# First product by pairs of units: both high runs, then both low runs, with a unit's high weights renewed behind its high run

## The chip, the cores and the metric

The kernel runs on one core of one Trainium2 chip. The metric is device time in microseconds of one execution; the runs of the kernel before are told by their median. A profile comes from one further execution, which has a time of its own.

## What is computed

A batch of 8 sequences of 256 tokens, 1024 features each, picks one of 16 weight matrices (1024 x 1024) per sequence. Each sequence is multiplied by its matrix (the first product). The result's features are permuted, cut into 16 heads of 64, and each head goes through its own small network: 64 to 256 (the second product), an exact gelu, 256 to 64 (the third). The features are put back in their old order and the input is added.

```
w = weight[adapter_ids]
t = einsum('bsi,boi->bso', x, w)
t = t[:, perm] in heads (b, h, d)
t = einsum('bhd,hdm->bhm', t, up)
t = gelu(t, approximate=False)
t = einsum('bhm,hmd->bhd', t, down)
out = x + t[:, argsort(perm)]
```

## The kernel before, in words

Everything is float32 at the border. For the first and second product each operand is split in a high part, a copy rounded to the type that TensorE multiplies fast (`fp32r`), and a low part, what the rounding left. ScalarE makes the high parts, VectorE subtracts to get the low parts. A product is then high weights by high and low input, plus low weights by high input.

**Units.** The first product has 32 units (`NL`): 8 sequences by 4 blocks of 256 output features. Unit g belongs to sequence g // 4. It has a high run of 16 matmuls of 512 columns (L577: two halves of 128 output features, 8 slices of the inner dimension, high and low input side by side in `x_pair`) and a low run of 16 matmuls of 256 columns (L583). Its output stands in one of 4 PSUM buffers (`y_bank`). VectorE adds the two column halves into `y_out` (`y_sum`, L462, one instruction per half), and ScalarE's queue sends that to DRAM (`y_park`, L344), where GpSimd gathers it again by permuted rows. Units 0 and 1 are done in pieces as their data arrive (`first_lora_piece`), and units 2 to 31 by `lora_unit`.

**Buffers.** Raw weights have 4 places (`WRAW`), the high and the low weights 2 each (`WS`), so `w_hi` of unit g overwrites that of g - 2. The input has 2 places, `y_out` 4. Raw weights are loaded from SP's queue (`load_w`, L214), unit g's as soon as the low half of g - 4 is made.

**Order.** Each engine's instructions stand in the order in which they are written; nothing is planned at run time. For each g, VectorE's loop does: at g = 2, 6, 10, ... first `x_low` (L442) of the next sequence, then `y_sum(g)`, then `w_low(g + 2)` (L433, two halves). At g = 16 and 17 it adds an `up_low` (L448), and at odd g from 17 on a `t_low` (L454). ScalarE's loop does: `x_high` (L333) at g = 2, 6, ..., then

```
if PAIR <= g < NL - 2 and g % LPB < 3:
    w_high(g + 2)
y_park(g)
if PAIR <= g < NL - 2 and g % LPB == 3:
    w_high(g + 2)
```

and then `up_high` (L338) and `t_high` (L351) at the places that answer to VectorE's. `w_high` (L327, two halves of 128 x 1024) waits for its load and, through `lora_done`, for the end of the low run of the unit two back. `w_low_half` waits for its `w_hi` half. TensorE does the units one after the other, each high run and then its low run; the high run waits for the bank, for the low input at the first unit of a sequence, and for each half of the high weights.

After unit 31 come four groups of the second and third product (`up_unit`, `down_unit`): 8 units each, with gelu on ScalarE. The first group's four banks are those of units 28 to 31, so they wait for those units' `y_sum`; `t_high(7)` follows `y_park(30)` on ScalarE, and VectorE's `t_low(7)` stands between `y_sum(30)` and `y_sum(31)`.

Of the kernel before, what the change touches and what calls it, by code (L numbers as in the profile page):

```python
# [19 lines left out]
OT = OU // P  # L20
LPB = D // OU
# [7 lines left out]
NL = B * LPB  # L29
# [20 lines left out]
WRAW, WS, XS = 4, 2, 2  # L50
YS, TG, SS, HS, XR = 4, 16, 8, 8, 10

PAIR, BANKS = 2, 4
# [20 lines left out]
def build(nc, x_cols, x_rows, x_late, w, up, down, perm, ids, out_rows):  # L74
# [3 lines left out]
    with ctx:  # L78
# [6 lines left out]
        def sem(name):  # L85
            return ctx.enter_context(nc.semaphore(name))
# [19 lines left out]
        with ExitStack() as first_product:  # L106
            x_pair = first_product.enter_context(nc.sbuf_tensor("x_pair", [P, XS, KT, 2, S], F32R))
            w_hi = first_product.enter_context(nc.sbuf_tensor("w_hi", [P, WS, KT, OU], F32R))
# [39 lines left out]
        up_hi_done = sem("up_hi_done")  # L148
        up_lo_done = sem("up_lo_done")
        first_half_done = sem("first_half_done")  # L150
        lora_done = sem("lora_done")
        y_summed = sem("y_summed")
        t_hi_done = sem("t_hi_done")
# [15 lines left out]
        def y_bank(g, o):  # L169
            return ps[g % BANKS][:, o, :].rearrange("p (c s) -> p c s", c=2)  # L170
# [21 lines left out]
        def w_landed(g):  # L192

            return 16 * (g // WRAW + (g % WRAW > PAIR))
# [116 lines left out]
        def _(act):  # L311
# [9 lines left out]

            def w_high(g):
                act.wait_ge(w_in[g % WRAW], w_landed(g))
                act.wait_ge(lora_done, OT * (g - WS + 1))
                for n in range(2):
                    k = slice(n * HALF, (n + 1) * HALF)
                    nc.scalar.activation(w_hi[:, g % WS, k, :], w_raw[:, g % WRAW, k, :], ACT.Copy).then_inc(w_hi_done, 1)  # L327
# [35 lines left out]
            for n in range(X_BY_ACT):  # L363
                k = slice(*FIRST[n])
# [22 lines left out]
            for n in range(2):  # L387
                third_w_high(n)
            w_high(PAIR + 1)

            for g in range(NL - 1):
                if g % LPB == 2 and g // LPB + 1 < B:
                    x_high(g // LPB + 1)
# [5 lines that stand above are left out]
                if g in UP_UNITS:  # L399
                    up_high(UP_UNITS.index(g))  # L400
                if g >= T_FROM and g % 2 == 1:
                    t_high((g - T_FROM) // 2)
# [26 lines left out]
        def _(dve):  # L429
            def w_low_half(g, n):  # L430
                k = slice(n * HALF, (n + 1) * HALF)
                dve.wait_ge(w_hi_done, 2 * (g - PAIR) + n + 1)
                nc.vector.tensor_tensor(w_lo[:, g % WS, k, :], w_raw[:, g % WRAW, k, :],  # L433
                                        w_hi[:, g % WS, k, :].bitcast(F32), ALU.subtract).then_inc(w_lo_done, 1)

            def w_low(g):
                for n in range(2):
                    w_low_half(g, n)
# [101 lines left out]
        def _(pe):  # L540
# [5 lines left out]
            def first_lora_piece(g, n):  # L546
                ks = range(*FIRST[n])
                pe.wait_ge(first_x_lo, n + 1)
                pe.wait_ge(first_w_hi[g], n + 1)
                for o in range(OT):  # L550
                    col = slice(o * P, (o + 1) * P)
                    for k in ks:
                        nc.tensor.matmul(y_bank(g, o), w_hi[:, g, k, col], x_pair[:, 0, k, :, :], start=(k == 0), stop=False)  # L553
                pe.wait_ge(first_w_lo[g], n + 1)
                for o in range(OT):
                    col = slice(o * P, (o + 1) * P)
                    for k in ks:
                        last = nc.tensor.matmul(y_bank(g, o)[:, 0, :], w_lo[:, g, k, col], x_hi[:, 0, k, :], start=False, stop=(k == KT - 1))  # L558
                    if n == PIECES - 1:
                        last.then_inc(lora_done, 1)  # L560
                if g == 0 and n == HALF_PIECE:
                    last.then_inc(first_half_done, 1)

            def lora_unit(g):
                b, ws = g // LPB, g % WS
                xs = b % XS
                if g % LPB == 0:
                    pe.wait_ge(x_lo_done, b)

                if g >= BANKS:  # L570
                    pe.wait_ge(y_summed, OT * (g - BANKS + 1))
                for o in range(OT):
                    col = slice(o * P, (o + 1) * P)
                    for k in range(KT):
                        if o == 0 and k % HALF == 0:
                            pe.wait_ge(w_hi_done, 2 * (g - PAIR) + k // HALF + 1)
                        nc.tensor.matmul(y_bank(g, o), w_hi[:, ws, k, col], x_pair[:, xs, k, :, :], start=(k == 0), stop=False)  # L577
                for o in range(OT):
                    col = slice(o * P, (o + 1) * P)
                    for k in range(KT):  # L580
                        if o == 0 and k % HALF == 0:
                            pe.wait_ge(w_lo_done, 2 * (g - PAIR) + k // HALF + 1)
                        last = nc.tensor.matmul(y_bank(g, o)[:, 0, :], w_lo[:, ws, k, col], x_hi[:, xs, k, :], start=False, stop=(k == KT - 1))  # L583
                    last.then_inc(lora_done, 1)
# [55 lines left out]
            for n in range(PIECES):  # L640
                for g in range(PAIR):
                    first_lora_piece(g, n)
            for g in range(PAIR, NL):
                lora_unit(g)
            for j in range(GROUPS):
                for f in range(GROUP * j, GROUP * (j + 1)):
                    up_unit(f)
# [37 lines left out]
```

## Time and profile before

| | |
|---|---|
| median of 3 runs | 291.27 us (291.27 to 292.23) |
| the profiled execution | 290.98 us |
| its span, first to last instruction | 289.2 us |
| TensorE busy | 284.2 us, 98% |
| VectorE, ScalarE, GpSimd busy | 198.9, 161.6, 96.1 us |
| granted TensorE clock, mean | 1.0 |
| first product from unit 2 on, in the span | 18.30 to 185.29 us |

The span is what the trace covers; the profiled execution's time is 1.8 us longer, for what lies around it. Busy times of different engines overlap. Matmuls are pipelined and their ends are modelled: a matmul of 512 columns has 389 ns in its row, while the next one starts some 230 ns after it. PE is TensorE's multiplying, PEld its weight loading, DVE is VectorE, ACT ScalarE, POOL GpSimd, SP the engine that issues loads; an engine's name with a q is its queue. L577 is line 577 of the kernel.

### The profile page before, as it was taken

What the parts mean: (1) busy time and instruction counts of PE and PEld (TensorE: products, weight loads), DVE (VectorE), ACT (ScalarE), POOL (GpSimd) and SP (SyncE); (2) the same over time, 40 slices, a digit from 0 to 9 for tenths busy, and PEclk for the clock granted to TensorE, in tenths of its full rate; (3) what the DMA queues carried; (4) which work ended last, traced back from release to release, by engine and by line L of the source; (5) the groups of instructions that cost most, each with busy time, mean ns of one, the idle gap of its engine ahead of it and who ended that gap; (6) DMA issues with size and microseconds to landing.
All of it is one profiled execution on the core that took longest, in us unless ns stands there. A gap on an engine that the chain in (4) does not pass through costs nothing.

```text
span 289.2 us, 4341 instructions
## 1 busy us (share of the span) xinstructions
PE 284.2 (98%) x1694; PEld 216.8 (75%) x1694; DVE 198.9 (69%) x227; ACT 161.6 (56%) x179; POOL 96.1 (33%) x96
## 2 busy tenths in 40 slices
PE   8999999999999999999999999999999999999994
PEld 7889888888988988888898898883376358338531
DVE  3699778669669689788778787362954675395333
ACT  5655454355245258338328333399579939948920
POOL 2000000048770003740000244075677773362054
PEclk9999999999999999999999999999999999999999
DMA  6999998899999998999898487565357743132033
GB/s 209 352 421 424 418 387 307 300 382 402 412 413 411 412 411 301 328 404 392 287 288 295 149 254 241 197 166 166 147 166 206 212 180 145 65 119 109 2 145 145
DMA packets 23796, 77.87 MB, mean 269 GB/s; under 512 B 2785, under 2 KB 11361, under 8 KB 18913
## 3 DMA queue, kind: packets, MB, share of 16 engines
q1 hardware_dynamic: 7056, 43.39, 39.3%
q0 software_dynamic: 7584, 25.18, 25.2%
q10 hardware_dynamic: 9136, 9.05, 9.0%
q8 instruction: 13, 0.21, 0.3%
q14 instruction: 7, 0.05, 0.1%
HBM read 60.82 MB, written 16.78 MB: 268 GB/s over the span
## 4 chain that ended last, share of the span: by engine, by line
PE 98%; POOL 1%; DVE 0%; issue 0%; POOLq 0%; DVEq 0%
PE ps L577 38%; PE ps L583 20%; PE ps L635 19%; PE ps L611 5%; PE ps L614 5%; PE ps L617 5%; PE ps L553 3%; PE ps L544 2%; PE ps L558 1%; POOL out_rows L287 1%; DVE w_raw L476 0%; DVE rows L491 0%; POOLq L307 0%; DVEq L475 0%
## 5 line engine op out<-in xcount | busy, mean ns | idle before, releaser
L577 PE MATMUL ps<-x_pair,w_hi 128*128 128x512 f32 x480 | 114.5, 391 | 0.0
L327 ACT ACTIVATE w_hi<-w_raw 128x1024 fp32r<-128x1024 f32 x58 | 58.3, 1053 | 81.6 <-PE ps L583 46.4
L577 PEld LDWEIGHTS ps<-x_pair,w_hi 128*128 128x128 f32 x480 | 88.2, 188 | 17.1
L433 DVE TENSOR_TENSOR w_lo<-w_raw,w_hi 128x1024 fp32r<-128x1024 f32 x60 | 71.0, 1223 | 17.5 <-ACT w_hi L327 16.8
L269 POOL DMA_INDIRECT t_raw<-y_rows,idx x32 | 36.5, 1141 | 98.9 <-DMA y_rows<-y_out 82.5
L583 PEld LDWEIGHTS ps<-x_pair,w_lo 128*128 128x128 f32 x480 | 61.5, 191 | 2.3
L583 PE MATMUL ps<-x_pair,w_lo 128*128 128x256 f32 x480 | 62.3, 283 | 0.0
L356 ACT ACTIVATE hidden<-ps 128x1024 f32<-128x1024 f32 x48 | 47.0, 1024 | 21.7 <-PE ps L617 20.1
L635 PE MATMUL ps<-hidden,down_sb 128*64 128x512 f32 (+1 forms) x264 | 55.8, 581 | 0.0
L462 DVE TENSOR_REDUCE y_out<-ps 128x256 f32<-128x512 f32 x64 | 42.6, 687 | 14.7 <-PE ps L583 14.5
L635 PEld LDWEIGHTS ps<-hidden,down_sb 128*64 128x64 f32 x264 | 18.6, 137 | 35.5 <-issue 29.4
L467 DVE COPY hidden<-ps 128x1024 f32<-128x1024 f32 x16 | 19.6, 1224 | 15.9 <-PE ps L617 15.9
L287 POOL DMA_INDIRECT out_rows<-w_raw,idx x16 | 16.4, 1024 | 28.7 <-DVE w_raw L476 28.4
L611 PE MATMUL ps<-t_hi,up_hi 64*128 64x512 f32 x128 | 25.4, 393 | 0.0
L614 PE MATMUL ps<-t_lo,up_hi 64*128 64x512 f32 x128 | 25.0, 387 | 0.0
L617 PE MATMUL ps<-t_hi,up_lo 64*128 64x512 f32 x128 | 24.9, 386 | 0.0
L282 POOL DMA_INDIRECT w_raw<-x_late,idx x8 | 7.9, 992 | 46.0 <-DVE w_lo L433 44.8
L476 DVE TENSOR_TENSOR w_raw<-ps,w_raw 128x512 f32<-128x512 f32 (+1 forms) x17 | 11.2, 658 | 16.1 <-PE ps L635 16.1
L454 DVE TENSOR_TENSOR t_lo<-t_raw,t_hi 128x512 fp32r<-128x512 f32 x32 | 21.0, 685 | 1.1 <-ACT t_hi L351 1.1
L287 POOL DMA_INDIRECT out_rows<-rows,idx x16 | 17.5, 1093 | 8.9 <-DVE rows L476 6.2
L351 ACT ACTIVATE t_hi<-t_raw 128x512 fp32r<-128x512 f32 x32 | 17.7, 632 | 4.1 <-DVE y_out L462 4.1
L476 DVE TENSOR_TENSOR rows<-ps,rows 128x512 f32<-128x512 f32 x16 | 11.0, 688 | 12.0 <-PE ps L635 11.8
(29 smaller groups left out, 158.3 us busy)
## 6 DMA issues: line engine op xcount, KB each, us to landing
w_raw<-w SPq DMA_DIRECT2D x29, 1024.0 KB, 8.3
y_rows<-y_out ACTq DMA_DIRECT2D x32, 256.0 KB, 9.3
x_raw<-x_cols SPq DMA_DIRECT2D x7, 1024.0 KB, 8.1
w_raw<-w SPq DMA_DIRECT2D x4, 256.0 KB, 4.4
w_raw<-w SPq DMA_DIRECT2D x2, 512.0 KB, 7.4
t_raw<-up SPq DMA_DIRECT2D x1, 1024.0 KB, 7.5
down_sb<-down SPq DMA_DIRECT2D x1, 1024.0 KB, 13.1
w_raw<-w SPq DMA_DIRECT2D x2, 384.0 KB, 6.3
```

The lines of the kernel that those rows point to most:

```text
L269: nc.gpsimd.indirect_dma_start(t_raw[:, f % TG, :], None, y_rows[0:D * (chunk + 1), :], rows_of(f)).then_inc(t_in[f % TG], 16)
L287: nc.gpsimd.indirect_dma_start(out_rows, rows_of(f), row_place(f), None).then_inc(written, 16)
L327: nc.scalar.activation(w_hi[:, g % WS, k, :], w_raw[:, g % WRAW, k, :], ACT.Copy).then_inc(w_hi_done, 1)
L356: nc.scalar.activation(place, up_banks(h)[:, :, :], ACT.Gelu).then_inc(gelu_done, 1)
L433: nc.vector.tensor_tensor(w_lo[:, g % WS, k, :], w_raw[:, g % WRAW, k, :], w_hi[:, g % WS, k, :].bitcast(F32), ALU.subtract).then_inc(w_lo ...
L462: nc.vector.tensor_reduce(y_out[:, g % YS, o, :], y_bank(g, o).rearrange("p c s -> p s c"), mybir.AxisListType.X, ALU.add).then_inc(y_summ ...
L577: nc.tensor.matmul(y_bank(g, o), w_hi[:, ws, k, col], x_pair[:, xs, k, :, :], start=(k == 0), stop=False)
L583: last = nc.tensor.matmul(y_bank(g, o)[:, 0, :], w_lo[:, ws, k, col], x_hi[:, xs, k, :], start=False, stop=(k == KT - 1))
L611: nc.tensor.matmul(acc[:, i, :], up_hi[own, f % FU, col], t_hi[own, ts, :], start=True, stop=False)
L614: nc.tensor.matmul(acc[:, i, :], up_hi[own, f % FU, col], t_lo[own, f % TG, :], start=False, stop=False)
L617: last = nc.tensor.matmul(acc[:, i, :], up_lo[own, f % FU, col], t_hi[own, ts, :], start=False, stop=True)
L635: last = nc.tensor.matmul(acc[h * DH:(h + 1) * DH, :], down_sb[:, 2 * (f % FU) + h, m, :], hidden[:, f % HS, m, h, tok], start=(m == 0), s ...
```

## The change

TensorE takes units 2 to 31 by pairs: the high run of g, the high run of g + 1, the low run of g, the low run of g + 1. `lora_unit` is cut into `lora_high` and `lora_low`. Each high run's last matmul adds one to a new semaphore, `w_hi_read`. From unit 4 on `w_high(g)` waits for that (the high run of g - 2) in place of the low run of g - 2, and each low half now itself waits for the low run of g - 2, whose `w_lo` it overwrites. The orders on ScalarE, VectorE, GpSimd and SP stay as they are.

```diff
--- before.py
+++ after.py
@@ -148,6 +148,7 @@
         up_hi_done = sem("up_hi_done")
         up_lo_done = sem("up_lo_done")
         first_half_done = sem("first_half_done")
+        w_hi_read = sem("w_hi_read")
         lora_done = sem("lora_done")
         y_summed = sem("y_summed")
         t_hi_done = sem("t_hi_done")
@@ -321,7 +322,10 @@
 
             def w_high(g):
                 act.wait_ge(w_in[g % WRAW], w_landed(g))
-                act.wait_ge(lora_done, OT * (g - WS + 1))
+                if g < PAIR + WS:
+                    act.wait_ge(lora_done, OT * (g - WS + 1))
+                else:
+                    act.wait_ge(w_hi_read, g - WS - PAIR + 1)
                 for n in range(2):
                     k = slice(n * HALF, (n + 1) * HALF)
                     nc.scalar.activation(w_hi[:, g % WS, k, :], w_raw[:, g % WRAW, k, :], ACT.Copy).then_inc(w_hi_done, 1)
@@ -430,6 +434,7 @@
             def w_low_half(g, n):
                 k = slice(n * HALF, (n + 1) * HALF)
                 dve.wait_ge(w_hi_done, 2 * (g - PAIR) + n + 1)
+                dve.wait_ge(lora_done, OT * (g - WS + 1))
                 nc.vector.tensor_tensor(w_lo[:, g % WS, k, :], w_raw[:, g % WRAW, k, :],
                                         w_hi[:, g % WS, k, :].bitcast(F32), ALU.subtract).then_inc(w_lo_done, 1)
 
@@ -561,7 +566,7 @@
                 if g == 0 and n == HALF_PIECE:
                     last.then_inc(first_half_done, 1)
 
-            def lora_unit(g):
+            def lora_high(g):
                 b, ws = g // LPB, g % WS
                 xs = b % XS
                 if g % LPB == 0:
@@ -574,7 +579,11 @@
                     for k in range(KT):
                         if o == 0 and k % HALF == 0:
                             pe.wait_ge(w_hi_done, 2 * (g - PAIR) + k // HALF + 1)
-                        nc.tensor.matmul(y_bank(g, o), w_hi[:, ws, k, col], x_pair[:, xs, k, :, :], start=(k == 0), stop=False)
+                        last = nc.tensor.matmul(y_bank(g, o), w_hi[:, ws, k, col], x_pair[:, xs, k, :, :], start=(k == 0), stop=False)
+                last.then_inc(w_hi_read, 1)
+
+            def lora_low(g):
+                ws, xs = g % WS, g // LPB % XS
                 for o in range(OT):
                     col = slice(o * P, (o + 1) * P)
                     for k in range(KT):
@@ -640,8 +649,11 @@
             for n in range(PIECES):
                 for g in range(PAIR):
                     first_lora_piece(g, n)
-            for g in range(PAIR, NL):
-                lora_unit(g)
+            for g in range(PAIR, NL, 2):
+                lora_high(g)
+                lora_high(g + 1)
+                lora_low(g)
+                lora_low(g + 1)
             for j in range(GROUPS):
                 for f in range(GROUP * j, GROUP * (j + 1)):
                     up_unit(f)
```

## Rows read from the trace of the kernel before

**Rows 1.** The page, part 1: busy us (share of the span) x instructions of each engine.
```profile
PE 284.2 (98%) x1694; PEld 216.8 (75%) x1694; DVE 198.9 (69%) x227; ACT 161.6 (56%) x179; POOL 96.1 (33%) x96
```

**Rows 2.** The chain that ended last, in order of time: start, us, what.
```profile
18.30 3.65 PE ps L577 x16
...
183.39 1.91 PE ps L583 x16
```

**Rows 3.** The waits: who waited for whom, us in total, times, longest.
```profile
ACT w_hi L327 <- PE ps L583: 46.4, 20, 3.6
...
ACT w_hi L327 <- DVE y_out L462: 33.7, 7, 5.2
...
SPq L214 <- DVE w_lo L433: 81.4, 20, 5.1
```

**Rows 4.** TensorE's timeline around unit 17: start, us, engine line op.
```profile
101.64 1.55 PE L577 MATMUL ps<-x_pair,w_hi 128*128 128x512 f32 x6
...
103.02 2.43 PE L577 MATMUL ps<-x_pair,w_hi 128*128 128x512 f32 x10
...
105.29 2.08 PE L583 MATMUL ps<-x_pair,w_lo 128*128 128x256 f32 x16
```

**Rows 5.** The timeline where unit 17's high run starts.
```profile
101.64 0.63 PE L577 MATMUL ps<-x_pair,w_hi 128*128 128x512 f32 x2
...
101.84 0.69 DVE L462 TENSOR_REDUCE y_out<-ps 128x256 f32<-128x512 f32 x1 [0.20 <-PE ps L583]
```

**Rows 6.** The timeline of VectorE behind unit 2's low run.
```profile
25.78 1.28 DVE L462 TENSOR_REDUCE y_out<-ps 128x256 f32<-128x512 f32 x2
...
26.98 2.35 DVE L433 TENSOR_TENSOR w_lo<-w_raw,w_hi 128x1024 fp32r<-128x1024 f32 x2
...
29.24 1.28 DVE L462 TENSOR_REDUCE y_out<-ps 128x256 f32<-128x512 f32 x2
```

**Rows 7.** The timelines of VectorE and ScalarE behind unit 15's low run.
```profile
96.27 0.69 DVE L462 TENSOR_REDUCE y_out<-ps 128x256 f32<-128x512 f32 x1 [0.20 <-PE ps L583]
...
96.99 0.37 ACTq L344 DMA_DIRECT2D y_rows<-y_out  x1
...
97.46 2.01 ACT L327 ACTIVATE w_hi<-w_raw 128x1024 fp32r<-128x1024 f32 x2 [4.69 <-DVE y_out L462]
```

**Rows 8.** The timeline of the first pieces.
```profile
6.57 0.42 ACT L375 ACTIVATE w_hi<-w_raw 128x256 fp32r<-128x256 f32 x1 [0.57 <-DMA w_raw<-w]
...
7.10 0.30 PEld L553 LDWEIGHTS ps<-x_pair,w_hi 128*128 128x128 f32 x2
...
7.13 0.70 PE L553 MATMUL ps<-x_pair,w_hi 128*128 128x512 f32 x2
```

**Rows 9.** The timeline behind unit 17's high run.
```profile
109.38 1.04 ACT L338 ACTIVATE up_hi<-t_raw 128x1024 fp32r<-128x1024 f32 x1
...
110.84 1.22 DVE L448 TENSOR_TENSOR up_lo<-t_raw,up_hi 128x1024 fp32r<-128x1024 f32 x1
...
110.84 1.90 ACT L333 ACTIVATE x_pair<-x_raw 128x2048 fp32r<-128x2048 f32 x1
...
111.97 0.69 DVE L454 TENSOR_TENSOR t_lo<-t_raw,t_hi 128x512 fp32r<-128x512 f32 x1
...
112.78 2.29 DVE L442 TENSOR_TENSOR x_pair<-x_raw,x_pair 128x2048 fp32r<-128x2048 f32 x1
...
114.99 1.28 DVE L462 TENSOR_REDUCE y_out<-ps 128x256 f32<-128x512 f32 x2
```

**Rows 10.** The line of the weight loads, L214.
```profile
DMA to landing us min/median/max: 4.9/8.3/11.9
```

**Rows 11.** The timeline at the start of the second product.
```profile
180.91 0.63 ACT L351 ACTIVATE t_hi<-t_raw 128x512 fp32r<-128x512 f32 x1 [4.12 <-DVE y_out L462]
...
185.22 0.50 PE L611 MATMUL ps<-t_hi,up_hi 64*128 64x512 f32 x2
...
187.17 0.19 PEld L611 LDWEIGHTS ps<-t_hi,up_hi 64*128 64x128 f32 x2
```

## Prediction

> **What bounds the kernel now.** I read the busy shares first: TensorE is busy for 98% of the span [rows 1]. A busy TensorE is not yet a bound, because the ends of its matmuls are modelled, so the chain of waits comes next. From unit 2, whose high run starts at 18.30, to the end of unit 31 at 185.29 (183.39 + 1.91, rounded), the chain is nothing but TensorE: high run, low run, high run, with no other engine between them [rows 2]. 166.99 us over 30 units is 5.567 us a unit, and 3.65 + 1.91 makes 5.56. So no unit of the first product waits for anything. A change here can gain only by closer matmuls, and loses whatever wait it lets in. The view of waits then says who is near to being late. The high conversion (L327) was released 20 times by the end of a low run, and 7 times by VectorE's sum of the output [rows 3]. The 7 are units 5, 9, 13, 17, 21, 25, 29: ScalarE's loop converts unit g + 2 and then parks unit g, but at g = 3, 7, ..., 27 it parks first. The diff leaves that order as it is.
>
> **Closer matmuls: the gain.** A high run's first six matmuls take 1.55 us, so their five gaps are (1.55 - 0.40) / 5 = 230 ns; ten late ones take 2.43, a gap of (2.43 - 0.39) / 9 = 226.7 ns; a low run's gap is (2.08 - 0.28) / 15 = 120 ns [rows 4]. Sixteen of each at the settled gaps make 16 x 0.2267 + 16 x 0.120 = 5.547, so one change from high to low and back costs 5.567 - 5.547 = 0.02 us. There were 30 of them and there will be 15: 15 x 0.02 = -0.3 us. Bounds: nothing, or -0.6 if the settling went wholly. I take -0.3.
>
> **The added waits on VectorE.** Each low half now also waits for the low run two units back. The sum of that unit stands earlier in VectorE's queue and waits for the same count, so the wait never blocks. As an extra step it costs between nothing and 0.13 us (what is left of the 0.50 us between a sum's end and the conversion behind the park, when the park's 0.37 is taken off, next paragraph); behind it stand the sums. I take nothing, and keep 2 x 0.13 a site for the range.
>
> **The moved wait on ScalarE.** The new wait is met at the end of a high run, but ScalarE must have got there. Let q = 4, 8, ..., 28, T the start of q's high run, and follow the conversion of q + 1, which stands behind the park of q - 1, so behind VectorE's sum of q - 1. In the new order unit q's and q + 1's high runs stand together, so q + 1 needs its weights at T + 3.65 (before: T + 5.57). The low runs of q - 2 and q - 1 stand just ahead of T.
> Low run q - 2 ends where low run q - 1 starts, T - 1.91; the sum's second half starts 0.20 after the next run's start (101.84 against 101.64) [rows 5]: T - 1.71. Two sums take 1.20 from start to next start, two low halves 2.26 (25.78, 26.98, 29.24) [rows 6]. So: half a sum, 0.60: T - 1.11, VectorE begins the two low halves of q, which its order puts before the sum of q - 1; T + 1.15, the sum of q - 1, whose inputs are long there; 1.28 later, T + 2.43, it ends. From a sum's end (96.27 + 0.69) to the conversion behind the park (97.46) are 0.50 us [rows 7]: T + 2.93. The conversion of the first half lasts 1.06 (half of the 2.01 pair and its tail): T + 3.99. Where a starved TensorE waited for such a conversion, it loaded weights 0.11 and multiplied 0.14 after its end (6.57 + 0.42, then 7.10 and 7.13), and the first two matmuls took 0.70 [rows 8] instead of 0.63 [rows 5]. So unit q + 1 starts at T + 4.13, 0.48 late, and pays 0.07 for the restart: **0.55 us**. The second half is there at T + 4.95 + 0.14 = 5.09, against 4.13 + 0.07 + 4 x 0.23 = 5.12: no second stop. The matmuls behind the stalled ones, the low runs of q, are ready by then and can't help, since they come later in TensorE's order.
> The Trainium skill, in "TensorE: Matmul & The Clock Gate", section "Step-by-step: what each phase is for", says that only weight loads are pulled ahead and matmuls stay in program order. No run here has yet shown TensorE in such a gap; by that rule the stop is paid whole, and without it the time would be that of the second rival.
> The same page, section "Back-to-back issue gap", gives N / 2.4 + 2.5 ns, 216 ns for 512 columns, while the trace has 227 to 230 [rows 4]. By the page a high run would last 3.45, q + 1 would be due 0.2 earlier, and seven stops would add 1.4 us to my sum; the measured run decides.
> **The other site is q = 20.** At units 16 and 17 VectorE also does the two up_low, and the first t_low. With T of unit 18: second sum half of 16 at -1.71, low 18 at -1.11, up_low 1.15, sum 17 at 2.28 (up_low to the next start 111.97 - 110.84 = 1.13 [rows 9]), low 19 at 3.48, up_low 5.74, t_low 6.87, x_low for the next batch 7.47. Its x_high is in time: sum 17 ends 3.56, ScalarE comes free 0.50 later at 4.06, up_high and t_high take 1.46 (109.38 to 110.84), x_high 1.90: 7.42. x_low takes 2.21 to the next start (112.78 to 114.99) [rows 9]: sum 18 at 9.68 instead of 8.44, low 20 at 10.88, sum 19 at 13.14 to 14.42, conversion of 21 at 14.92, its matmuls at 16.12. They are due at 11.11 + 3.65 = 14.76: 1.36 late, 1.43 with the restart. At the other q, with T' for the start of q - 2, x_high begins 0.50 behind the sum of q - 3, at T' + 2.93 (0.5 more where a t_high stands before it), so x_low at T' + 4.87 or 5.4, and the next sum may start at 7.1 or 7.6. Its input is there at 11.11 - 1.91 - 0.96 + 0.20 = 8.44: 0.8 us of cover, and a VectorE later by more than that pays.
> Sites: 6 x 0.55 + 1.43 = **+4.73 us**. The other conversions stand behind no sum of the unit just finished: that of q + 3 starts behind the sum of q, 0.5 before its pair begins, and has its first half 3 us before it is due; those of even units are done 1.6 us (q = 20) to 4 us ahead.
>
> **What else moves.** A load waits on SP's queue for the low halves that free its buffer (L214, 81.4 us of waiting already [rows 3]). At q = 4 these begin at 26.98 and are done by 29.3, T being 18.30 + 2 x 5.567 = 29.4 on the chain; now they end at T + 1.2 for q and, behind the late conversion, T + 6.4 for q + 1. So loads go out 1.3 to some 3 us later, while q + 5 is due at T + 22.2 + 3.65: less 2.0 for its conversion and 6.4, a lead of 17.5, where the longest landing was 11.9 [rows 10]. 5.6 us to spare: I take nothing. The end: sum 30 now ends 1.02 before the second product starts (185.22), t_high(7) begins 0.50 later and lasts 0.63, t_low(7) begins at +0.14 and stands ahead of sum 31, which ends at 0.14 + 0.60 + 1.28 = 2.02. The second product's fourth bank wants it at 187.17 - 185.22 = 1.95 [rows 11]. With the hand-over about 0.1 lost. GpSimd's gathers wait for the same parks of odd units, as early as before but for the stops.
>
> **Sum.** 4.73 - 0.3 + 0.1 = +4.5 on the profiled execution's 290.98: 295.5. The median of the runs is 0.29 above that, 291.27; I forecast 295.7.
>
> **Rivals.**
> *More than the chain.* The cover of 0.8 us in front of x_low is eaten, by slower VectorE steps or the added waits, and each site costs what q = 20 does: 7 x 1.43 = 10.0 instead of 4.7 us, 301.0. For it: four chained steps in front of x_low, each 0.03 to 0.06 slower in some rows. Against: that makes some 0.3, not 0.8.
> *Not slower: the conversion is in time or the gap is filled.* Decides if VectorE's and ScalarE's steps from low run to conversion are 0.48 us shorter than rows of the old order, or if TensorE goes on with products that are ready. Then -0.3 + 0.1: 290.8 (291.1 against the median). Against: every step is a row, and the order on ScalarE is fixed.
> *Loads come late.* It decides from a landing of 17.5 us on; each microsecond above stops TensorE once per such load. Three loads 1 us over are +3, 298.7. For it: a landing of 11.9 happened with loads sent out early, and later ones crowd. Against: 5.6 us of spare.
> *The pair order gives more.* Settling goes wholly and the site costs are hidden: -0.6, 290.4 to 290.7; still within 0.5%.
>
> **How the numbers follow.** Forecast 62% (294.2 to 297.6: 0.3 either way for the gain, 0 to 1.8 for the added waits, and 1.0 below if each site is 0.15 shorter); more than the chain 12%; late loads 8%; not slower 13%; more gain 5%. Half of the last goes to faster, as I may miss a gain. A measurement of this kernel tells 0.5%, about 1.5 us, from no change: faster 0.03, same 0.15, slower 0.82. The range runs from 292.9, a third of the forecast loss, to 299.0, which takes in the late loads and the lower part of the first rival.
>
> **What would show it.** Right: the chain of waits of the new kernel has VectorE and ScalarE pieces at seven places, a unit = 5, 9, ... 29 starting its high run about 0.5 late, unit 21 about 1.4; the waits view lists weight loads of the high line waiting for ScalarE 7 times; between them a pair takes 11.11 us. Wrong: a TensorE chain without breaks; a stop at units of even number or at a low run; conversions released by a DMA.

## The result and the profile after

| | before | after |
|---|---|---|
| median of 8 runs | 291.27 us (290.89 to 292.23) | 296.33 us (295.69 to 296.50) |
| ratio | | 1.0166, 95% interval 1.0153 to 1.0179 |
| span of the profiled execution | 289.2 us | 294.9 us |
| TensorE busy | 284.2 us, 98% | 285.7 us, 97% |
| granted TensorE clock, mean | 1.000 | 0.997 |
| chain that ended last, TensorE's share | 98% | 81% |

The change makes the kernel 1.7% slower. The forecast was 295.7 with a range of 292.9 to 299.0. (Among the timings that accompany the last three experiments, one run of the kernel before took 410.40 us at a granted clock of 0.659; it is left out of every ratio and median here.) The granted clock was 1.00 all through the first product of the changed kernel, so the loss is not one of clock. The first sight of it is the last line of the table: other engines now stand in the chain. Where the first product began and ended, and how long four units take, the chain shows in order of time (start, us, what):

```profile
19.09 7.28 PE ps L582 x32
...
41.92 7.28 PE ps L582 x32
...
64.75 7.28 PE ps L582 x32
...
190.95 0.43 PE ps L620 x2
```

L582 is the high run (L577 before), L592 the low run, L620 the second product. From unit 2 to the second product are 190.95 - 19.09 = 171.86 us, against 185.29 - 18.30 = 166.99 before [rows 2]: +4.87. Two pairs take 64.75 - 41.92 = 22.83, before 4 x 5.567 = 22.27. What follows the first product takes 103.9 us to the end of the span in both. So the loss lies in the first product, all but some 0.2 us of it: the medians are 5.06 apart, and the 0.19 between 5.06 and 4.87 stay open. (The two profiled executions are 5.7 apart, since the one of the changed kernel began unit 2 0.8 us later, with its first data. In the nine profiled executions of this case, of nine kernels, unit 2 begins anywhere between 18.1 and 18.9.)

The same view between 86 and 126 us, over one ordinary site (q = 16, the run from 87.62 being units 14 and 15) and the one at q = 20:

```profile
87.62 7.28 PE ps L582 x32
94.90 1.93 PE ps L592 x16
...
97.46 0.38 DVE w_lo L438
...
99.73 1.29 DVE y_out L467 x2
...
101.04 0.37 ACTq L348
...
101.51 1.07 ACT w_hi L331
102.57 0.14 issue
102.71 3.91 PE ps L582 x16
...
110.45 7.28 PE ps L582 x32
117.73 3.83 PE ps L592 x32
...
125.25 1.06 ACT w_hi L331
```

A pair without a stop is one TensorE piece of 7.28 and one of 3.83. At units 16 and 17 the piece of 32 is broken: the chain leaves TensorE at the end of a low run of 16 (unit 14's), goes through VectorE's low halves of unit 16 (L438), the sum of unit 15 (L467), the park's issue on ScalarE's queue (L348) and the conversion (L331), and comes back 0.14 after that for the high run of 17. At unit 21 ScalarE's conversion at 125.25 is again what TensorE waits for. Nothing of the chain is a DMA here.

VectorE's timeline around T = 98.57, the start of unit 16's high run, shows each step of the forecast:

```profile
92.35 2.29 DVE L447 TENSOR_TENSOR x_pair<-x_raw,x_pair 128x2048 fp32r<-128x2048 f32 x1 [0.19 <-ACT x_pair L337]
95.96 0.69 DVE L467 TENSOR_REDUCE y_out<-ps 128x256 f32<-128x512 f32 x1 [1.32 <-PE ps L592]
...
97.46 2.35 DVE L438 TENSOR_TENSOR w_lo<-w_raw,w_hi 128x1024 fp32r<-128x1024 f32 x2
99.73 1.28 DVE L467 TENSOR_REDUCE y_out<-ps 128x256 f32<-128x512 f32 x2
```

Low 16 begins at T - 1.11, the sum of 15 at T + 1.16, and x_low, which is done at 94.64, leaves VectorE idle for 1.32 before the sum of 14 is due. And TensorE's own:

```profile
98.57 3.82 PE L582 MATMUL ps<-x_pair,w_hi 128*128 128x512 f32 x16
102.71 3.91 PE L582 MATMUL ps<-x_pair,w_hi 128*128 128x512 f32 x16 [0.33 <-ACT w_hi L331]
106.46 0.76 PE L592 MATMUL ps<-x_pair,w_lo 128*128 128x256 f32 x5
```

The high run of 17 starts at T + 4.14; T + 4.13 was worked out. It then takes 106.46 - 102.71 = 3.75 to the next run, while the second 16 of an unbroken 32 take 7.28 - 3.65 = 3.63: the restart costs 0.12 (at unit 21 0.10). Its first two matmuls take 0.70, as in the first pieces [rows 8], where two in a row take 0.63 [rows 5]:

```profile
102.71 0.70 PE L582 MATMUL ps<-x_pair,w_hi 128*128 128x512 f32 x2 [0.33 <-ACT w_hi L331]
```

That is 0.07 of the 0.12. The rest lies in the matmuls right behind them, whose starts are 229 to 240 ns apart before they settle at 227.

The waits of the changed kernel (who waited for whom, us in total, times, longest) count the stops and show too little time for them:

```profile
PEld ps L582 <- issue: 6.0, 7, 1.6
...
PE ps L582 <- ACT w_hi L331: 3.2, 7, 1.2
...
ACT w_hi L331 <- DMA w_raw<-w: 2.9, 2, 1.9
```

Seven stops, as said. But the 3.2 us count only from a modelled end: a matmul's row lasts 389 ns while the next one is due after 227 [rows 4], so each stop shows 0.16 too little, and the restart isn't in it at all. The weight loads' own seven waits are put down to "issue", where the prediction had looked for ScalarE as their releaser. The price is read from the period. The kernel without stops below takes 11.114 us a pair, so an ordinary site costs 22.83 - 2 x 11.114 = 0.60 (0.64 at q = 12), and q = 20, whose two pairs take 23.72, costs 1.49. The seven make 5.16, which is the 4.87 lost and the 0.29 gained.

### The profile page after: what moved, and what is told of

It reads as the page before. It is cut to its first block, busy times and chain, and to the rows that moved or that the text cites. A ratio compares the mean times of both kernels' runs of the same rounds, so it can differ in the third digit from the quotient of the medians.

```text
span 294.9 us, 4401 instructions
## 1 busy us (share of the span) xinstructions
PE 285.7 (97%) x1694; PEld 215.8 (73%) x1694; DVE 196.8 (67%) x227; ACT 160.8 (55%) x179; POOL 99.7 (34%) x96
## 4 chain that ended last, share of the span: by engine, by line
PE 81%; issue 5%; DVE 4%; ACT 3%; DMA 2%; SPq 1%; ACTq 1%; POOL 1%; DVEq 0%; POOLq 0%
PE ps L582 30%; PE ps L644 18%; PE ps L592 16%; PE ps L620 5%; PE ps L623 5%; PE ps L626 5%; DVE y_out L467 3%; ACT w_hi L331 3%; DMA w_raw<-w 2%; DVE w_lo L438 1%; PE ps L558 1%; SPq L228 1%; ACTq L348 1%; POOL out_rows L288 1%; PE ps L563 1%
## 5 line engine op out<-in xcount | busy, mean ns | idle before, releaser
L582 PE MATMUL ps<-x_pair,w_hi 128*128 128x512 f32 x480 | 113.6, 391 | 3.2 <-ACT w_hi L331 3.2
L582 PEld LDWEIGHTS ps<-x_pair,w_hi 128*128 128x128 f32 x480 | 88.3, 188 | 23.9 <-issue 6.0
L331 ACT ACTIVATE w_hi<-w_raw 128x1024 fp32r<-128x1024 f32 x58 | 57.6, 1048 | 73.2 <-DVE y_out L467 64.7
L438 DVE TENSOR_TENSOR w_lo<-w_raw,w_hi 128x1024 fp32r<-128x1024 f32 x60 | 70.6, 1218 | 12.0 <-ACT w_hi L331 11.2
L270 POOL DMA_INDIRECT t_raw<-y_rows,idx x32 | 38.6, 1206 | 101.0 <-DMA y_rows<-y_out 85.6
L467 DVE TENSOR_REDUCE y_out<-ps 128x256 f32<-128x512 f32 x64 | 42.3, 686 | 29.4 <-PE ps L592 29.4
L592 PEld LDWEIGHTS ps<-x_pair,w_lo 128*128 128x128 f32 x480 | 59.6, 192 | 1.2
L592 PE MATMUL ps<-x_pair,w_lo 128*128 128x256 f32 x480 | 59.9, 283 | 0.0
L360 ACT ACTIVATE hidden<-ps 128x1024 f32<-128x1024 f32 x48 | 46.9, 1024 | 18.1 <-PE ps L626 16.4
L620 PE MATMUL ps<-t_hi,up_hi 64*128 64x512 f32 x128 | 25.4, 393 | 0.0
L283 POOL DMA_INDIRECT w_raw<-x_late,idx x8 | 8.6, 1078 | 45.8 <-DVE w_lo L438 44.6
L288 POOL DMA_INDIRECT out_rows<-rows,idx x16 | 17.5, 1093 | 8.9 <-DVE rows L481 6.2
```

The costliest lines, as they stand in the source:

```text
L270: nc.gpsimd.indirect_dma_start(t_raw[:, f % TG, :], None, y_rows[0:D * (chunk + 1), :], rows_of(f)).then_inc(t_in[f % TG], 16)
L288: nc.gpsimd.indirect_dma_start(out_rows, rows_of(f), row_place(f), None).then_inc(written, 16)
L360: nc.scalar.activation(place, up_banks(h)[:, :, :], ACT.Gelu).then_inc(gelu_done, 1)
L467: nc.vector.tensor_reduce(y_out[:, g % YS, o, :], y_bank(g, o).rearrange("p c s -> p s c"), mybir.AxisListType.X, ALU.add).then_inc(y_summ ...
L582: last = nc.tensor.matmul(y_bank(g, o), w_hi[:, ws, k, col], x_pair[:, xs, k, :, :], start=(k == 0), stop=False)
L620: nc.tensor.matmul(acc[:, i, :], up_hi[own, f % FU, col], t_hi[own, ts, :], start=True, stop=False)
```

## Experiments

Each is an edit of the changed kernel, and was timed beside the kernel before on the same chip (medians of before: 291.13 in the first four, 291.34 in the last three).

**The conversion always first.** ScalarE's order alone:

```diff
-                if PAIR <= g < NL - 2 and g % LPB < 3:
+                if PAIR <= g < NL - 2:
                     w_high(g + 2)
                 y_park(g)
-                if PAIR <= g < NL - 2 and g % LPB == 3:
-                    w_high(g + 2)
```

> The pair order with one change on ScalarE: at every unit the conversion of g + 2 stands ahead of the park of g, also at g = 3, 7, ..., 27. Theory (the stop comes from the conversion of q + 1 standing behind the park, and so the sum, of q - 1): that conversion now starts about T - 0.5, its first half is there by T + 0.7, due at T + 3.65: no stop at any of the seven sites, first product 30 units in 166.7 us (5.557 a unit against 5.567 before), time 296.3 - 5.2 = 291.1. Rival A (VectorE has too much to do in a pair): stops stay, at low runs or at unit 21, 1.5 us or more in all, 292.6 or more. Rival B (the new wait for a high run is what makes the conversion late): no change, 296.3.

Measured 290.92 us, ratio to before 0.9990 (0.9977 to 1.0003): all stops are gone. TensorE's timeline at q = 16 has no break, and the chain runs from 18.48 to 181.35 + 3.83 = 185.18, 166.70 us, 0.29 less than before.

```profile
96.11 7.44 PE L580 MATMUL ps<-x_pair,w_hi 128*128 128x512 f32 x32
```

```profile
18.48 7.28 PE ps L580 x32
...
181.35 3.83 PE ps L590 x32
```

ScalarE's timeline shows why: the conversion of 17 (95.59) stands behind the park of 14 and starts 0.52 before T = 96.11; half of it is done 3.1 us before it is due.

```profile
95.59 2.01 ACT L331 ACTIVATE w_hi<-w_raw 128x1024 fp32r<-128x1024 f32 x2 [3.84 <-DVE y_out L465]
```

Rivals A and B fall: neither VectorE's work in a pair nor the new wait costs TensorE anything that shows once that one order is turned.

**The sum first.** The other link of the chain, VectorE's order; a conversion then also waits for the low halves that read its place before:

```diff
-                y_sum(g)
+                if g % LPB != 3:
+                    y_sum(g)
+                if g % LPB == 2:
+                    y_sum(g + 1)
                 if 0 < g < NL - 2:
                     w_low(g + 2)
...
                     act.wait_ge(w_hi_read, g - WS - PAIR + 1)
+                    act.wait_ge(w_lo_done, 2 * (g - WS - PAIR + 1))
```

> The pair order with ScalarE's order as changed, but VectorE sums unit q - 1 ahead of the low halves of q (at the seven sites, and at the last pair), and each conversion also waits for the low halves of the unit whose place it takes. Theory: the sum of q - 1 then ends at T + 0.20 + 0.69 = T + 0.89, the conversion starts at T + 1.4 and TensorE could have it at T + 2.6, due at T + 3.65: no stop, 291.1; the low halves of q come 2 us later and are due 7 us later. So either order is enough. Rival A (the park on ScalarE costs it, whatever VectorE does): stops stay at 0.6, 296.3. Rival C (VectorE's backlog only moves): unit 21 keeps a stop of about 1, 292 to 292.5.

Measured 291.11 us, ratio 0.9996 (0.9983 to 1.0010): no stop either, so it takes both orders to make one. At five of the seven sites the sum of q - 1 is where the expectation put it, its second half at T + 0.20. At q = 20, behind VectorE's extra work for units 16 and 17, it ends at T + 1.06 and not at T + 0.89. At q = 16 the step was not as I had it (T = 96.40):

```profile
96.40 7.44 PE L586 MATMUL ps<-x_pair,w_hi 128*128 128x512 f32 x32
96.64 1.29 DVE L468 TENSOR_REDUCE y_out<-ps 128x256 f32<-128x512 f32 x2 [1.27 <-DMA y_rows<-y_out]
...
98.45 3.91 ACT L332 ACTIVATE w_hi<-w_raw 128x1024 fp32r<-128x1024 f32 x4 [6.34 <-DVE y_out L468]
```

The sum of 15 starts at T + 0.24 and is one piece of two, released by a DMA, the landing of the park that frees its place in `y_out`; so the conversion starts at T + 2.05 and not at T + 1.4, and its half is there 0.4 us before it is due. This is the one sum of the execution that waited for a park (1.3 us): sums this early come near a second limit, which shows in the waits of neither kernel.

**The old wait.** The pair order without the renewal behind the high run:

```diff
-                if g < PAIR + WS:
-                    act.wait_ge(lora_done, OT * (g - WS + 1))
-                else:
-                    act.wait_ge(w_hi_read, g - WS - PAIR + 1)
+                act.wait_ge(lora_done, OT * (g - WS + 1))
```

> The pair order alone: the conversion of g waits for the low run of g - 2, as in the kernel before, and not for the high run. Theory: the conversion of q can start only at T - 1.65 and is done at T + 0.4, so VectorE's low halves of q begin at T - 0.55 in place of T - 1.11 and the sum, the park and the conversion of q + 1 follow 0.55 later: stops of about 1.15 in place of 0.60 at six sites, little at unit 21, where VectorE is later anyway: 296.3 + 3.3 = 299.6. Rival B (the renewal behind the high run changes nothing, since ScalarE's order sets all): 296.3. Rival D (renewal behind the high run is what stops TensorE): below 296.

Measured 299.93 us, ratio 1.0311 (1.0295 to 1.0327). The timeline at q = 16, T = 99.47:

```profile
97.81 1.06 ACT L328 ACTIVATE w_hi<-w_raw 128x1024 fp32r<-128x1024 f32 x1 [4.04 <-PE ps L589]
...
98.90 2.36 DVE L435 TENSOR_TENSOR w_lo<-w_raw,w_hi 128x1024 fp32r<-128x1024 f32 x2 [0.46 <-ACT w_hi L328]
...
99.47 3.81 PE L579 MATMUL ps<-x_pair,w_hi 128*128 128x512 f32 x16
101.18 1.28 DVE L464 TENSOR_REDUCE y_out<-ps 128x256 f32<-128x512 f32 x2
...
102.96 2.01 ACT L328 ACTIVATE w_hi<-w_raw 128x1024 fp32r<-128x1024 f32 x2 [3.14 <-DVE y_out L464]
...
104.16 3.91 PE L579 MATMUL ps<-x_pair,w_hi 128*128 128x512 f32 x16 [0.88 <-ACT w_hi L328]
```

Conversion of 16 at T - 1.66, low 16 at T - 0.57 in place of T - 1.11, sum at T + 1.71, conversion of 17 at T + 3.49, its matmuls at T + 4.69: the stop is 1.04 and not 0.49. So with the pair order the change's second half, the renewal behind the high run, is worth 3.6 us (299.93 - 296.33), and the loss comes with the pair order. One part of the expectation missed: unit 21 was to gain little, but its stop grew by 0.55 like the others. VectorE's timeline shows it starting two units earlier, at unit 18 (T = 111.74):

```profile
110.02 0.69 DVE L464 TENSOR_REDUCE y_out<-ps 128x256 f32<-128x512 f32 x1 [0.20 <-PE ps L589]
111.17 2.36 DVE L435 TENSOR_TENSOR w_lo<-w_raw,w_hi 128x1024 fp32r<-128x1024 f32 x2 [0.46 <-ACT w_hi L328]
```

Low 18 waits until T - 0.57 for its conversion; from there VectorE is without a gap up to the sum of 19, so the whole row of its steps is 0.55 late.

**No added wait.** The low halves without their new wait:

```diff
                 dve.wait_ge(w_hi_done, 2 * (g - PAIR) + n + 1)
-                dve.wait_ge(lora_done, OT * (g - WS + 1))
```

> The pair order without the added wait in the low halves (the sum that stands ahead in VectorE's queue waits for the same count). Theory: the wait is always met and costs nothing on the chain: 296.3, within 0.2. Rival (the forecast's upper bound, 0.13 for each of two halves at seven sites): 294.5.

Measured 296.16 us, 0.17 below the changed kernel's median and inside its runs. In the chain two pairs take 64.26 - 41.45 = 22.81, against 22.83 with the wait: it costs nothing that shows.

```profile
41.45 7.28 PE ps L581 x32
...
64.26 7.28 PE ps L581 x32
```

**The park first twice as often.** ScalarE's order alone again, the other way: the park stands first at every odd unit.

```diff
-                if PAIR <= g < NL - 2 and g % LPB < 3:
+                if PAIR <= g < NL - 2 and g % 2 == 0:
                     w_high(g + 2)
                 y_park(g)
-                if PAIR <= g < NL - 2 and g % LPB == 3:
+                if PAIR <= g < NL - 2 and g % 2 == 1:
                     w_high(g + 2)
```

> The pair order with the park ahead of the conversion at every odd unit, not only at g = 3, 7, ..., 27: also at g = 5, 9, ..., 29, so units 7, 11, ..., 31 get the late conversion too. Theory: the same chain stands in front of them (sum, two low halves, sum, park, conversion), so six more stops of 0.6, and one at unit 19 of (4.06 + 1.06 + 0.14 - 3.65) + 0.1 = 1.7, as the first up_low stands in its chain; unit 21 gets up to 0.4 more, since x_high stands behind the later conversion: 296.3 + 3.6 + 1.7 + 0.3 = 301.9. Rival (the seven stops belong to those units for another reason: the batch's new input at q, its load, or x_low): no new stops, 296.3.

Measured 302.08 us, ratio 1.0362 (1.0345 to 1.0378). The waits count 14 stops where there were 7, in pairs that bring no new input:

```profile
PE ps L582 <- ACT w_hi L331: 7.0, 14, 1.5
```

The one at unit 19, in the chain, has the up_low in it that the forecast put there, between the low halves of 18 and the sum of 17 (unit 18's T = 111.87: the two sums from 114.24, conversion at T + 4.07, matmuls at T + 5.27, 4.06 and 5.26 expected):

```profile
113.02 1.22 DVE up_lo L453
114.24 1.21 DVE y_out L467 x2
...
115.94 1.06 ACT w_hi L331
...
117.14 3.92 PE ps L582 x16
```

**The low run between.** TensorE's order, in the seven pairs alone:

```diff
                 lora_high(g)
-                lora_high(g + 1)
-                lora_low(g)
+                if g % LPB == 0:
+                    lora_low(g)
+                    lora_high(g + 1)
+                else:
+                    lora_high(g + 1)
+                    lora_low(g)
                 lora_low(g + 1)
```

> The changed kernel, but TensorE does the low run of q (ready since T + 1.2) between the high runs of q and q + 1 in the seven pairs that have the late conversion; eight pairs stay as changed, and ScalarE and VectorE are left alone. Theory (TensorE stands still with work that is ready behind the waiting matmul): q + 1 is now due at T + 5.57, its conversion is there at T + 4.14, at unit 21 at 5.05: no stop; 0.02 x 8 = 0.16 us under the kernel before, 291.0. Rival (a late conversion costs its lateness wherever it stands, or the chain moves with the order): stops stay, 294 to 296.

Measured 291.31 us, ratio 0.9997 (0.9988 to 1.0007). The conversion is as late as in the changed kernel: unit 16's high run begins at 96.24, and the conversion of 17 2.93 after that.

```profile
99.17 3.90 ACT L331 ACTIVATE w_hi<-w_raw 128x1024 fp32r<-128x1024 f32 x4 [8.13 <-DVE y_out L467]
```

But the low run of q now stands in front of the high run that needs it, and the chain is all TensorE (on the chain q = 16 starts at 96.40, a modelled end):

```profile
85.29 7.28 PE ps L582 x32
92.57 3.83 PE ps L592 x32
96.40 3.65 PE ps L582 x16
100.06 1.91 PE ps L592 x16
101.97 3.65 PE ps L582 x16
105.62 1.91 PE ps L592 x16
107.53 7.28 PE ps L582 x32
```

So in the changed kernel TensorE stands still with work that is ready. In "TensorE: Matmul & The Clock Gate", section "Step-by-step: what each phase is for", the Trainium skill has matmuls in program order, only weight loads being pulled ahead; these runs agree: low 16's halves were there at 99.81 in the changed kernel (97.46 + 2.35), TensorE stood still from 102.22 (98.57 + 3.65) to 102.71 without touching them, and the same products in front of the late run took 5.0 us off the time (296.33 to 291.31).

**The conversion first, without the added wait.** The first edit and the one of the added wait together.

> The pair order with the conversion always ahead of the park, and without the added wait in the low halves. Theory: as the kernel with the conversion first, 290.9; in the trace 11.114 us a pair, so 0.3 less than before over 15 pairs, about 0.1%, which five rounds may or may not tell from none. Rival (the added waits cost something that the stops hid): 290.6 or less.

Measured 290.87 us, ratio 0.9989 (0.9980 to 0.9998). This is clearly faster than the changed kernel, and about 0.1% faster than the one before, by an interval that only just leaves out no change. It is not told apart from the first edit (0.9990), so the added waits cost nothing that shows here either, and the rival of 290.6 or less did not come. What the pair order gains is better read from the chain of that first edit: 0.29 us of 166.99.

## Why the prediction came out

- **Where and how often: as forecast.** Seven sites, units 5, 9, ..., 29, from ScalarE's order, found in the waits of the kernel before [rows 3]; two times as many when that order is spread, none when it is turned.
- **The chain's terms: as worked out, but for the restart.** Forecast for the sum, the conversion and the matmuls: T + 1.15, 2.93, 4.13; measured at q = 16 T + 1.16, 2.94, 4.14. Together the seven stops are 0.1 us longer than forecast, 0.04 of it at unit 21 and 0.03 at unit 13. At unit 21, from unit 18's start at 110.29: conversion 14.92 and measured 125.25 - 110.29 = 14.96, x_low and the sums on the way within 0.04:

```profile
117.79 2.28 DVE L447 TENSOR_TENSOR x_pair<-x_raw,x_pair 128x2048 fp32r<-128x2048 f32 x1
119.99 1.28 DVE L467 TENSOR_REDUCE y_out<-ps 128x256 f32<-128x512 f32 x2
121.19 2.35 DVE L438 TENSOR_TENSOR w_lo<-w_raw,w_hi 128x1024 fp32r<-128x1024 f32 x2
123.45 1.28 DVE L467 TENSOR_REDUCE y_out<-ps 128x256 f32<-128x512 f32 x2
```

- **The restart was undersized.** This step missed. The forecast took 0.07 from the first two matmuls of a first piece [rows 8] and nothing for those behind them; here 3.75 - 3.63 = 0.12, so an ordinary site costs 0.60 and not 0.55. Over seven sites that is +0.33 us, and with the 0.1 of the stops it makes the 0.44 between 4.87 and 4.73 - 0.3. Why the matmuls behind a restart are slower is not shown; the granted clock was 1.00.
- **The gain: as forecast.** 166.70 against 166.99 without stops, -0.29 for -0.3. So the rival *The pair order gives more*, -0.6, did not come.
- **The end: 0.1 forecast, none found**, 103.9 in both.
- **The added waits: nothing**, their upper bound of 1.8 us fell with the run that left them out.
- **Loads: nothing.** Two conversions were released by a load, as many as before, both ahead of the first stop, and the longest landing was 12.0 us where 17.5 were forecast to be free. So *Loads come late* did not come.
- **The other estimate of a high run, 3.45,** which the prediction worked out from the Trainium skill ("TensorE: Matmul & The Clock Gate", section "Back-to-back issue gap", where 216 ns is the gap of isolated matmuls), would have put a stop at 0.69 and the time 1.4 higher. TensorE's stops are 0.49 against a run of 3.65, so the trace disagrees with that estimate.
- **The sum on paper.** 4.73 - 0.3 + 0.1 on a median of 291.27 is 295.8 and not 295.7. With this 0.1, the terms that missed (0.33 and 0.1 too little, 0.1 too much at the end) leave some 0.2 of the 0.63 us between 295.7 and 296.33 unexplained.
- **The rivals.** *More than the chain* did not come: 1.32 us were left in front of the sum at q = 16, and 0.85 at q = 24 and 28, where a t_high stands before x_high; 0.8 was forecast there. *Not slower* is what the turned order gives, and shows that the forecast hung on one line of ScalarE's loop. Neither of that rival's conditions was met: the steps were not 0.48 us shorter, and TensorE did not go on with products that were ready.

## What to carry to other kernels

When work is regrouped on the bound engine, list for each helper engine what stands in its queue ahead of the step that is now due earlier: a due time that moves from 5.57 to 3.65 us turns a harmless order into a stop. The waits view of the kernel before named the place: seven conversions were released by VectorE's sum and twenty by TensorE, and the exception was the step to follow. A pairing worth 0.3 us can't carry one late hand-over of 0.6 us per four units, and turning two lines of a helper's loop took the loss away.

## What was not expected

A TensorE that restarted was not at its pace at once: 16 matmuls took 3.75 us after a stop of half a microsecond, and 3.63 in a row. The view of waits gave 3.2 us for stops that cost 5.16 in the period, because the idle time counts from modelled ends and leaves out the restart. And with the sum first, one sum of the seven that were moved ahead met the landing of a park begun four units before (it began at T + 0.24; in the changed kernel it begins at T + 1.16), which no wait of the kernel before had shown. That landing took 21.5 us, where the median of the parks was 6.1.
